# A fused deformable convolution, attention and expert kernel: compact attention operands, a gate on raw tokens, plain roots

**Profile.** How to read it: one execution, slowest core, us unless ns; L and a number is a source line. 1 busy time by engine, 2 the same in 40 slices (tenths; PEclk the granted TensorE clock), 3 DMA queues, 4 the chain that set the end, 5 groups by cost and what they waited for, 6 DMA issues and landing times.

```text
span 110.5 us, 2277 instructions
## 1 busy us (share of the span) xinstructions
PE 92.4 (84%) x946; PEld 71.1 (64%) x946; DVE 66.0 (60%) x131; ACT 46.8 (42%) x102; POOL 22.2 (20%) x17
## 2 busy tenths in 40 slices
PE   6999965062683699999999999989999988889990
PEld 5656643051572678788598887767887864558970
DVE  0570692999999992994792843273333474536222
ACT  5131284022443446976457754253415242454410
POOL 6000473999998000000000000000000000000000
PEclk9999999555555579999999999999999999999999
DMA  3999300000000000000000000000000000000002
GB/s 91 283 326 362 121 0 0 12 6 0 0 6 0 0 0 0 6 0 0 6 0 0 6 0 0 0 0 6 3 0 6 0 0 0 0 0 9 0 0 95
DMA packets 2269, 3.71 MB, mean 34 GB/s; under 512 B 560, under 2 KB 1488, under 8 KB 2256
## 3 DMA queue, kind: packets, MB, share of 16 engines
q1 hardware_dynamic: 2112, 3.20, 8.7%
q10 hardware_dynamic: 144, 0.33, 1.0%
HBM read 3.27 MB, written 0.26 MB: 32 GB/s over the span
## 4 chain that ended last, share of the span: by engine, by line
PE 61%; DVE 6%; ACT 1%; issue 1%
PE bank L761 14%; PE bank L782 9%; PE bank L872 4%; PE bank L863 4%; PE bank L803 3%; DVE hats L364 3%; PE bank L711 3%; PE bank L842 2%; PE bank L900 2%; PE bank L880 2%; PE bank L908 1%; PE bank L857 1%; PE bank L850 1%; PE bank L914 1%; PE bank L884 1%; PE bank L808 1%
## 5 line engine op out<-in xcount | busy, mean ns | idle before, releaser
L364 DVE TENSOR_TENSOR hats<-hat_y,hat_x 128x1152 f32<-128x1152 f32 (+2 forms) x17 | 30.8, 1848 | 1.8 <-issue 1.6
L761 PE MATMUL bank<-table,hats 128*128 128x128 f32 x144 | 23.3, 315 | 10.1 <-DVE hats L364 10.1
L599 ACT COPY wts<-bank 128x512 f32<-128x512 f32 x36 | 19.7, 592 | 22.4 <-PE bank L761 22.4
L761 PEld LDWEIGHTS bank<-table,hats 128*128 128x128 f32 x144 | 18.6, 161 | 13.1 <-DVE hats L364 8.3
L782 PE MATMUL bank<-wts,gn_t 128*32 128x128 f32 x256 | 13.2, 298 | 0.0
L281 POOL TENSOR_TENSOR v_d<-v_t,table 128x1024 f32<-128x1024 f32 x4 | 12.3, 3103 | 0.0
L782 PEld LDWEIGHTS bank<-wts,gn_t 128*32 128x32 f32 x256 | 7.6, 113 | 2.8 <-issue 1.7
L786 PE MATMUL bank<-wts,gn_t 128*32 128x64 f32 x64 | 9.0, 230 | 0.0
L720 PE MATMUL bank<-gn_pad,w_off 128*72 128x256 f32 x36 | 8.2, 381 | 0.3 <-DVE gn_pad L324 0.3
L259 POOL TENSOR_TENSOR hat_y<-table,off_t 128x576 f32<-128x576 f32 (+1 forms) x3 | 6.0, 2030 | 10.2 <-DVE off_t L485 10.2
L786 PEld LDWEIGHTS bank<-wts,gn_t 128*32 128x32 f32 x64 | 7.5, 118 | 0.2
(11 more groups left out here) (126 smaller groups left out, 130.5 us busy)
## 6 DMA issues: line engine op xcount, KB each, us to landing
table<-in_table SPq DMA_DIRECT2D x1, 724.5 KB, 5.7
q_t<-in_q_t SPq DMA_DIRECT2D x1, 512.0 KB, 5.7
v_t<-in_v_t SPq DMA_DIRECT2D x1, 512.0 KB, 7.0
w<-in_w SPq DMA_DIRECT2D x2, 256.0 KB, 5.2
w_off<-in_w_off ACTq DMA_DIRECT2D x1, 324.0 KB, 3.2
x_in<-in_x SPq DMA_DIRECT2D x2, 128.0 KB, 3.4
out<-y SPq DMA_DIRECT2D x2, 128.0 KB, 1.7
gate_w<-in_gate_w SPq DMA_DIRECT2D x1, 128.0 KB, 6.0
```

Of the source, the lines that this page charges most:

```text
L364: dve.tensor_tensor(out[:, taps], hy[:, taps].unsqueeze(3).broadcast_to([P, n, nr, W]), hx[:, taps].unsqueeze(2).broadcast_to([P, n, nr, W ...
L599: act.copy(wts[:, n % 2, 512 * i:512 * i + 512], ring[f % RING][:]).then_inc(s["evac"], 1)
L761: mm = pe.transpose(ring[f % RING][:, (slot % 4) * P:(slot % 4 + 1) * P], hats_of(mode, u)[:, i * P:(i + 1) * P], ident)
```

**Starting point.**

| what | value |
|---|---|
| time, median of 3 runs | 115.95 us (112.17, 116.2 and 115.95) |
| the profiled execution's own time | 112.31 us |
| its span in the profile | 110.5 us |
| busy in the span: PE, DVE, ACT, POOL | 92.4, 66.0, 46.8, 22.2 us |
| mean granted clock of TensorE | 0.907 |

**Reference program.**

```python
x = x + deform_conv(gn(x), w_off, b_off, w_dcn)       # 3x3, 9 taps, bilinear samples
t = tokens(x)                                         # (8 images, 256 tokens, 32 channels)
Z = ln(t)                                             # attention, 4 layers of 8 heads, no softmax
for i in range(4):
    res = 0
    for j in range(8):
        res = res + (Z @ Q[i, j] @ Z.T) @ (Z @ V[i, j].T) / 256
    Z = Z + res / 8
t = t + Z
u = ln(t)                                             # experts: each of 16 picks 8 tokens of an image
probs = softmax(u @ gate_w.T + gate_b, over tokens)
topv, topi = top_k(probs, 8)                          # per image and expert
pooled = sum over k of u[topi] * topv
out = gelu(pooled @ w1 + b1) @ w2 + b2
t = t + scatter_add(out * topv, topi)
```

**Patch.**

- q_t and v_t hold four heads on the partitions and are a quarter as large. `v_d` and the work of GpSimd on it are gone. The Gram matrix of each image is kept repeated down the partitions, so heads and part run as 32x32 tiles of PE: heads 16 matmuls of 64 columns in place of one of 256, part 8 of 32 columns and one with a constant identity in place of 8 of 128. The step comes from PSUM with one DVE operation that scales, repeats and masks; the part, repeat and spread steps are gone. A second DVE operation writes the unmasked copy `step_c`, in which next multiplies.
- The gate is applied to x2 with centred weights (`gate_c`), and its result is multiplied by the reciprocal root per token, transposed to the logits' layout (`ln_rep`). Tokens are no longer transposed back a second time.
- The inverse roots are one reciprocal of ACT's square root, without a refining step.
- Pooling runs in 32-column tiles. x2 is put into the output banks by a matmul with the identity, and the second half of the output is copied and stored by ACT.

The diff, cut to its core:

```diff
-            pool.wait_ge(s["qv_in"], 32)
-            for l in range(LAYERS):
-                pool.tensor_tensor(v_d[:, l].rearrange("p h (b c) -> p h b c", b=GB),
-                                   v_t[:, l].unsqueeze(2).broadcast_to([P, HEADS, GB, C]),
-                                   same_image3.unsqueeze(1).broadcast_to([P, HEADS, GB, C]),
-                                   ALU.mult).then_inc(s["vd_done"], 1)
...
-                dve.wait_ge(s["gn_var"], g + 1)
-                link(dve.tensor_scalar(r[:, g, 0:1], gn_mv[:, g, 1:2], EPS, None, ALU.add))
-                inverse_root(r[:, g, 0:1], r[:, g, 2:3], s["gn_std"], g + 1, r[:, g, 1:2], r[:, g, 3:4], r[:, g, 5:6],
-                             r[:, g, 4:5])
+                dve.wait_ge(s["gn_std"], g + 1)
+                link(dve.reciprocal(r[:, g, 4:5], r[:, g, 1:2]))
...
+            def ln_scale(g):
+                st = lambda k: ln_s[:, 0, k, g, :]
+                dve.wait_ge(s["ln_std"][g], 1)
+                link(dve.reciprocal(st(6), st(3)))
...
+            def token_scale(g):
+
+                dve.wait_ge(s["ln_std"][g], 2)
+                dve.reciprocal(ln_r[:, :, g, :], ln_s[:, 1, 3, g, :].rearrange("p (h b) -> p h b", h=2)).then_inc(s["recip_done"], 1)
+                dve.wait_ge(s["recip_done"], g + 1)
+                for h in range(2):
+                    dve.tensor_copy(ln_rep[:, h, :, g, :], ln_r[:, h, g, :].unsqueeze(1).broadcast_to([P, E, GB])).then_inc(s["scale_rep"], 1)
+                dve.tensor_tensor(z_t[1][g][:].rearrange("p h (b c) -> p h b c", b=GB),
+                                  tok_ps[g][:, 0:T].rearrange("p (h b c) -> p h b c", h=2, b=GB),
+                                  ln_r[:, :, g, :].unsqueeze(3).broadcast_to([P, 2, GB, C]),
+                                  ALU.mult).then_inc(s["zt_done"][g], 1)
...
+            def gram_copy(g):
+
                 dve.wait_ge(s["gram_mm"][g], 1)
-                dve.tensor_tensor(gram[g][:], tok_ps[g][:, 0:P], at["same_image"], ALU.mult).then_inc(s["gram_done"][g], 1)
-
-            def chain_part(l, g):
-
-                dve.wait_ge(s["part_mm"][g], l + 1)
-                dve.scalar_tensor_tensor(out=part[g][:], in0=chain_ps[g][:, 0:P], scalar=1.0 / (T * HEADS),
-                                         in1=at["first_identity"], op0=ALU.mult, op1=ALU.add).then_inc(s["part_done"][g], 1)
+                dve.tensor_copy(gram[g][:], tok_ps[g][:, 2 * P:3 * P]).then_inc(s["gram_done"][g], 1)
 
             def chain_step(l, g):
+
                 dve.wait_ge(s["step_mm"][g], l + 1)
-                dve.tensor_tensor(step[g][:], chain_ps[g][:, P:2 * P], at["same_image"],
-                                  ALU.mult).then_inc(s["step_done"][g], 1)
+                dve.scalar_tensor_tensor(out=step[g][:].rearrange("p (b c) -> p b c", b=GB),
+                                         in0=chain_ps[g][:, T:T + C].unsqueeze(1).broadcast_to([P, GB, C]),
+                                         scalar=1.0 / (T * HEADS), in1=same_image3, op0=ALU.mult,
+                                         op1=ALU.mult).then_inc(s["step_done"][g], 1)
+                if l < LAYERS - 1:
+                    dve.tensor_scalar(step_c[g][:].rearrange("p (b c) -> p b c", b=GB),
+                                      chain_ps[g][:, T:T + C].unsqueeze(1).broadcast_to([P, GB, C]),
+                                      1.0 / (T * HEADS), None, ALU.mult).then_inc(s["comp_done"][g], 1)
 
             def chain_gram(l, g):
+
                 dve.wait_ge(s["ga_mm"][g], l + 1)
-                dve.tensor_tensor(ga[g][:], rep_ps[g][:, P:2 * P], at["same_image"],
+                dve.tensor_tensor(ga[g][:], chain_ps[g][:, T + C:T + C + P], at["same_image"],
                                   ALU.mult).then_inc(s["ga_done"][g], 1)
-
-            def chain_next(l, g):
-                dve.wait_ge(s["next_mm"][g], l + 1)
-                dve.tensor_copy(gram[g][:], chain_ps[g][:, 2 * P:3 * P]).then_inc(s["gram_done"][g], 1)
...
             def experts():
-                logit = logit_ps[0][:, 0:T]
-                dve.wait_ge(s["lg_mm"], 1)
-                dve.max(top[:], logit).then_inc(s["top_done"], 1)
+                dve.wait_ge(s["scale_mm"], 1)
+                dve.wait_ge(s["raw_done"], 1)
+                dve.tensor_tensor(logit[:], scale_ps[:, 0:T], raw[:], ALU.mult).then_inc(s["logit_done"], 1)
+                dve.wait_ge(s["logit_done"], 1)
+                dve.max(top[:], logit[:]).then_inc(s["top_done"], 1)
                 dve.wait_ge(s["top_done"], 1)
-                dve.tensor_scalar(neg_max[:], top[:, 0:1], -1.0, None, ALU.mult).then_inc(s["top_done"], 1)
-                link(dve.match_replace(logit_r[:], top[:], logit, -3.0e38))
-                issue(dve.tensor_tensor(chosen[:], logit, logit_r[:], ALU.not_equal))
+                link(dve.tensor_scalar(neg_max[:, 0:1], top[:, 0:1], gate_b[:, 0:1], -1.0, ALU.add, ALU.mult))
+                dve.tensor_scalar(neg_max[:, 1:2], neg_max[:, 0:1], gate_b[:, 0:1], None, ALU.add).then_inc(s["top_done"], 1)
+                link(dve.match_replace(logit_r[:], top[:], logit[:], -3.0e38))
+                issue(dve.tensor_tensor(chosen[:], logit[:], logit_r[:], ALU.not_equal))
...
-                for g in range(G):
-                    dve.wait_ge(s["pl_mm"], g + 1)
-                    dve.tensor_tensor(pool_d[:, g], pool_ps[g][:, 0:GB * E], at["image_expert"],
-                                      ALU.mult).then_inc(s["pl_done"], 1)
+                dve.wait_ge(s["pl_mm"], 1)
+                dve.tensor_tensor(pool_d[:], pool_ps[:, 0:G * E].unsqueeze(1).broadcast_to([P, GB, G * E]), same_image3,
+                                  ALU.mult).then_inc(s["pl_done"], 1)
...
-                for g in range(G):
-                    dve.wait_ge(s["y_mm"], g + 1)
-                    dve.tensor_tensor(y[g][:], ch_ps[g][:, 0:T], x2[g][:], ALU.add).then_inc(s["y_done"], 1)
+                dve.wait_ge(s["y_mm"], 1)
+                dve.tensor_copy(y[0][:], y_ps[0][:, 0:T]).then_inc(s["y_done"], 1)
...
+            act.wait_ge(s["y_mm"], 2)
+            act.copy(y[1][:], y_ps[1][:, 0:T]).then_inc(s["y1_done"], 1)
+            act.wait_ge(s["y1_done"], 1)
+            act.dma_start(ap["out"][1], y[1][:]).then_inc(s["out_done"], 16)
...
             def gram_start(g):
 
                 pe.wait_ge(s["zt_done"][g], 1)
+                for b in range(GB):
+                    q = slice(b * C, (b + 1) * C)
+                    for h in range(2):
+                        for r in range(4):
+                            mm = pe.matmul(tok_ps[g][r * C:(r + 1) * C, 2 * P + b * C:2 * P + (b + 1) * C], z_t[0][g][:, h, q],
+                                           z_t[0][g][:, h, q], start=(h == 0), stop=(h == 1), tile_position=(0, r * C),
+                                           skip_group_check=True)
+                mm.then_inc(s["gram_mm"][g], 1)
...
             def chain_heads(l, g):
 
                 pe.wait_ge(s["gram_done"][g], l + 1)
-                pe.matmul(tok_ps[g][:, 0:HEADS * C], gram[g][:], q_t[:, l, :], start=True, stop=True).then_inc(s["qg_mm"][g], 1)
+                for b in range(GB):
+                    for r in range(4):
+                        rows = slice(r * C, (r + 1) * C)
+                        mm = pe.matmul(chain_ps[g][rows, b * 2 * C:(b + 1) * 2 * C], gram[g][rows, b * C:(b + 1) * C],
+                                       q_t[rows, l, :], start=True, stop=True, tile_position=(r * C, r * C),
+                                       skip_group_check=True)
+                mm.then_inc(s["qg_mm"][g], 1)
 
             def chain_part(l, g):
 
                 pe.wait_ge(s["qg_done"][g], l + 1)
-                pe.wait_ge(s["vd_done"], l + 1)
-                for k in range(HEADS // 4):
-                    for r in range(4):
-                        h = 4 * k + r
-                        mm = pe.matmul(chain_ps[g][r * C:(r + 1) * C, 0:P], qg[g][:, h * C:(h + 1) * C], v_d[:, l, h, :],
-                                       start=(k == 0), stop=(k == HEADS // 4 - 1), tile_position=(0, r * C),
-                                       skip_group_check=True)
-                mm.then_inc(s["part_mm"][g], 1)
-
-            def chain_step(l, g):
-
-                pe.wait_ge(s["part_done"][g], l + 1)
-                pe.matmul(chain_ps[g][:, P:2 * P], at["spread"], part[g][:], start=True, stop=True).then_inc(s["step_mm"][g], 1)
-
-            def chain_repeat(l, g):
-
-                pe.matmul(rep_ps[g][:, 0:P], at["spread"], gram[g][:], start=True, stop=True).then_inc(s["rep_mm"][g], 1)
+                pe.matmul(chain_ps[g][:, T:T + C], ident, at["step_identity"], start=True, stop=False, skip_group_check=True)
+                for half in range(2):
+                    for b in range(GB):
+                        at_b = b * 2 * C + half * C
```

(172 more changed lines are left out.)

129 lines of the change are left out of this document (41 added, 88 removed).

**Forecast.** DVE, slowed by GpSimd, was taken to bound the early convolution, and PE's work the chain. Convolution 7.5, chain 3.0, tail 1.5 and start 0.3 us made 12.3 off 112.31, 100.0 us; likeliest 100.5, range 96.5 to 105 us.

**Outcome.** The kernel now needs 7.9% less time.

The changed kernel takes 103.77 us (median of 10 runs, 103.06 to 106.15) against 114.1 us before (median of 10 runs, 112.14 to 116.2). The ratio is 0.921, with a 95% interval from 0.917 to 0.926: 7.9% faster. Each kernel runs in a faster and a slower state, and the ratio compares only the faster runs, while the medians count all ten.

What follows compares the result with a forecast made beforehand.

Steps and rivals of the forecast that it cites:

- The main cause: Convolution: without GpSimd's 12.30 us of `v_d`, DVE's work beside it takes about 4.5 us and PE speeds up sooner; 7.5 us off.
- the backlog: Convolution: PE first has a backlog at half clock, so 7.5 us of the 7.8 us were counted.
- PE's work is the path: Chain: PE busy 4.98 of 5.00 us; 0.65 us a layer and group, 4.5 us over seven, less 1.5 us latency: 3.0 us.
- The tail: After the chain: second transposition back, its copy, refining steps and one output copy go, small work comes; 1.5 us off.
- The start: Start of the kernel: 0.3 us off for the root.
- The other side: Convolution and chain: GpSimd not the cause, heads' small tiles run one by one; about 118 us, chance 0.02 of over 2% slower.

**Why the prediction was right in its direction and too large in its size.**

The kernel was forecast to take 100.5 us, with 12.3 us off the span; it takes 103.77 us, and the span fell by 7.6 us. Against the 115.95 us known then, the forecast was a ratio of 0.87 with a range of 0.83 to 0.91; measured, by the runs that can be compared, it is 0.921, a gain of 7.9%. That 103.77 us lies in the stated range of 96.5 to 105 us owes something to luck: the convolution and the start gave 1.5 us more than forecast, which hides part of the 6.2 us by which the chain and the tail fell short.

The measured gain has one cause: GpSimd no longer multiplies beside DVE's hat products. The convolution, where this happens, became 8.55 us shorter, more than the whole gain of 7.6 us. Loading the V matrices alone gave as much, so the rest of the change came to nothing: the order of ACT's copies and two falls of TensorE's clock took back what the smaller chain and tail gave.

**The main cause, right.** The prediction held that GpSimd's multiplications slowed DVE's hat products, and that these starved PE. Loading the V matrices instead of building them, in the kernel before and with nothing else changed, took 103.82 us, the same as the whole change; putting the multiplications back into the changed kernel took 113.91 us. The first four products take 11.50 us beside them and 7.18 us without. The stage gave 8.55 us and not 7.5, nearly all that DVE gained. DVE came to the product of the fifth unit 8.6 us sooner, beyond the earlier start (27.76 in place of 37.16 us). That is three products that fell from 3.50 to 1.35 us and one TENSOR_SCALAR that fell from 2.62 to 0.45 us. PE was back at full clock from about 28 us and not from about 40 us, and the backlog that the forecast had allowed for cost nothing that shows. The Trainium skill (SBUF — State Buffer, section "Who interferes with whom") states that a DVE instruction with two SBUF inputs contends with a GpSimd instruction that reads SBUF, and not with one that only writes. The runs agree on both halves: a product took 3.50 us beside multiplications and 1.35 us without, and 1.35 us beside memsets, GpSimd instructions that only write, when these were put in the place of the multiplications.

**The step that failed: "PE's work is the path" in the chain.** The prediction read PE's 4.98 of 5.00 us busy as a bound that would stay, priced the removed matmuls at 0.65 us for each layer and group, 4.5 us over seven interleaved steps, gave back 1.5 us and took 3.0 us off. The chain became 2.18 us longer (25.53 to 27.71 us). Two things were wrong in it.

- The removed work was smaller. The two steps that went, repeat and spread step, were 0.22 us each, as priced. But part, the step that multiplies by V, did not shrink to 0.3 us: the constant matmul and the eight small ones occupy PE's queue 0.54 us (67.77 to 68.31 us), where the eight wide ones took 0.57 us (76.84 to 77.41 us before). And heads, the step that multiplies the Gram matrix by Q, holds PE 0.58 us in 16 tiles (75.34 to 75.92 us) where one wide matmul held it 0.44 us (78.67 to 79.11 us before). That is about 0.33 us a layer and group, half of the 0.65 us assumed.
- With PE relieved, the path ran through ACT, whose order was not looked at. The heads' copy stood behind the other group's Gram copy and a copy of z, 1.3 us late, and PE waited 0.91 us for it in each of two layers. Moving that one copy ahead took the kernel from 103.77 to 101.02 us and the chain to 24.13 us, 1.4 us less than before. So the compact chain does carry a gain, near half of the predicted 3.0 us. With the old order and the clock at 1.00 throughout (seen in one execution, with memsets on GpSimd in the convolution) the chain took 26.43 us: the order cost 2.3 us. The other 1.3 us, up to 27.71 us, is TensorE's granted clock, which fell to 0.50 between 80 and 82 us, where before it was 1.00 throughout the chain. It fell in three profiles with these waits and stayed up in one with the same waits, so what brings it down is open.

**The tail.** Predicted 1.5 us for the steps that go, measured 0.44 us. The price was right and the clock was not foreseen: PE works off the matmuls that put x2 into the output banks and eight filler matmuls at half clock, and the transposes of the route, the table that sends tokens to experts, start 1.0 us after its first half is ready (94.35 against 93.3 us). The same tail at full clock, with the same eight fillers, was seen in the execution with the multiplications put back: the wait was 0.1 us and the tail 15.9 us, 1.5 us less than before.

**The start.** Predicted 0.3 us, measured 0.79 us: 0.48 us from the shorter root, counted from the arrival of x to the first offset matmul (2.15 us before, 1.67 us after), and 0.31 us because x itself arrived earlier (3.54 against 3.85 us), which is not shown to be the change's doing.

**The other side** was that GpSimd is not the cause and that the small tiles of heads run one by one, at four times the time of one wide matmul. Neither happened: the 16 tiles of 64 columns hold PE's queue for 0.58 us, against 0.44 us for the wide one.

**What to carry to other kernels.**

Work on an engine that nobody waits for is not free when it holds up the one that sets the pace: compare the duration of one and the same instruction in a stretch where the other engine is busy with one where it is idle, before anything else is rewritten. Here loading the data instead was worth all of the gain. When an engine that was busy throughout is relieved, the next bound is often the order of another engine's queue; walk one period and ask, for each operand, when it was ready and when it was taken.

**What the runs showed of the hardware that was not expected.**

- A TENSOR_SCALAR on DVE with one input and 576 elements a partition (0.45 us, 0.78 ns an element, against 1.17 ns for the products) took 7.90 us beside twelve GpSimd memsets of 0.9 us, and 2.62 us beside the multiplications. In the first case it ended only 0.3 us behind the last of the memsets. The Trainium skill, on the page and in the section named above, says that a DVE instruction in a 2-port mode and a GpSimd instruction block each other, the second to come waiting for the first. That this instruction ran in such a mode is not shown; the run shows a wait through some eight memsets in a row, and not through one. It was seen in the slowest of four executions (111.92 us); whether the others, from 102.36 us, had it is not shown.
- GpSimd was held up as well: its multiplications took up to 3.47 us beside the products and 2.56 us where no product finished beside one. A product took 3.50 us and ended 1.2 us after the multiplication beside it. Two engines that take turns would look like this; it was not tested.
- PE's granted clock fell to 0.50, which is 1.2 GHz, in the chain after two layers in which PE was busy 3.97 of 5.00 us and 1.09 of 2.00 us, and again in the gate after 0.60 of 2.00 us. The first dip is absent where ACT's order keeps PE busy. But the stretches with little work do not suffice: in the execution with memsets PE was busy 1.09 of 2.00 us from 84 us and 0.64 of 2.00 us from 94 us, and its clock stayed at 1.00. Windows of the changed kernel:

```profile
76.00:78.00 2.00, 1.09 (x6) 0.85 (x6) 0.00 (x0) 1.09 (x4) 0.00 (x0) 1.00 0.03 8
...
80.00:82.00 2.00, 2.00 (x22) 1.64 (x22) 0.49 (x2) 0.00 (x0) 0.00 (x0) 0.50 0.00 0
...
88.00:90.00 2.00, 0.60 (x4) 0.20 (x3) 1.11 (x5) 1.79 (x4) 0.00 (x0) 0.93 0.00 0
90.00:92.00 2.00, 2.00 (x6) 1.70 (x7) 1.39 (x6) 0.75 (x2) 0.00 (x0) 0.50 0.00 0
```
